# Second attention: keys made ahead, output weights folded into the value weights, softmax divided before it is turned

### What does this kernel compute?

```python
x = x + L0_xattn(layernorm(x), ctx)     # 16 heads, normed q, k, v
x = x + L0_ffn(layernorm(x))            # 8 experts, the best 2
x = x + L1_xattn(layernorm(x), ctx)     # one head:
    # q = xn @ Wq.T + bq;  k = ctx @ Wk.T + bk;  v = ctx @ Wv.T + bv
    # attended = softmax(q k^T / sqrt(128)) @ v
    # (xn + attended) @ Wo.T + bo
x = x + L1_ffn(layernorm(x))            # 64 experts, the best 8, and a shared one
```

### What does the change do?

Three things change. (1) `w_ctx` gets L1's Wv as it is, and a product ahead of the first pipeline multiplies it with Wo, so that `V1` holds ctx Wv^T Wo^T; the value bias goes through Wo into the output bias `rows[R_BO1]`. `V1` is copied by ScalarE straight from PSUM, so `qkv` is three blocks wide, and `turn_xc` waits for that copy. (2) All eight key projections run ahead of the first group, in banks `psU`, and the biased keys replace `ctxT`. (3) The softmax is divided (`normalise`) before it is turned, and xn Wo^T and p V1 are added up in one PSUM bank; `attended`, `turn_r`, `r_copy` and `attend` go.

```diff
# attention0
-                wait_free(dve, v1_kept, b, 2)
-                V.tensor_tensor(qkv[:, p, :], psA[:, 0:4 * P], g.rows[:, R_QKV:R_QKV + 4 * P], ALU.add).then_inc(qkv_ready, 1)
+                V.tensor_tensor(qkv[:, p, :], psA[:, 0:3 * P], g.rows[:, R_QKV:R_QKV + 3 * P], ALU.add).then_inc(qkv_ready, 1)
...
-                A.activation(g.V1[:, ds(b, 1), :].rearrange("p a k -> p (a k)"), qkv[:, p, 3 * P:4 * P], ACT.Copy).then_inc(v1_kept, 1)
+                A.activation(g.V1[:, ds(b, 1), :].rearrange("p a k -> p (a k)"), psA[:, 3 * P:4 * P], ACT.Copy).then_inc(v1_kept, 1)
...
+            act.wait_ge(product_done, 1)
+            A.activation(g.w_ctx[:, 3 * P:4 * P], psS[0][:, 0:P], ACT.Copy).then_inc(product_ready, 1)
...
                 wait_free(pe, qkv_ready, b, 1)
+                wait_free(pe, v1_kept, b, 1)
...
+            T.matmul(psS[0][:, 0:P], g.w_ctx[:, 3 * P:4 * P], g.w_small[:, 136:264], start=True, stop=True).then_inc(product_done, 1)
+            pe.wait_ge(product_ready, 1)
# layer1, VectorE
-            def sum_inverse(n):
+            def normalise(n):
                 dve.wait_ge(p1_ready, 4 * n + 4)
+                V.reciprocal(rden[:, :], den[:, :]).then_inc(rden_ready, 1)
                 if n > 0:
-                    dve.wait_ge(r_ready, 4 * n)
-                V.reciprocal(rden[:, :], den[:, :]).then_inc(rden_ready, 1)
+                    dve.wait_ge(p1_turned, n)
+                dve.wait_ge(rden_ready, n + 1)
+                V.tensor_tensor(pn[:, :, :], p1[:, :, :], bcast(rden[:, :].unsqueeze(2), P, LOTS, NK), ALU.mult).then_inc(pn_ready, 1)
...
-                V.scalar_tensor_tensor(r[:, j, :], psB[:, P * j:P * j + P], rden[:, j:j + 1], xn2[:, j, :], ALU.mult, ALU.add).then_inc(r_ready, 1)
...
                 if f == 0:
+                    normalise(n)
+                if f == 2:
                     p_copy(n)
-                if f == 1:
-                    sum_inverse(n)
-                if f == 2 or f == 3:
-                    attended(n, 2 * f - 4)
-                    attended(n, 2 * f - 3)
-                if f == 7:
+                if f == 5:
                     residual(n)
...
+            dve.wait_ge(bv_done, 1)
+            V.tensor_tensor(g.rows[:, R_BO1:R_BO1 + P], psW[0][:, P:2 * P], g.rows[:, R_BO1:R_BO1 + P], ALU.add).then_inc(bo1_ready, 1)
# layer1, ScalarE
                 act.wait_ge(k_done, n + 1)
-                if n > 0:
-                    act.wait_ge(s_done, n)
-                A.activation(k1T[:, :], psA[:, 0:LOTS * NK], ACT.Identity, bias=g.cols[:, BK1:BK1 + 1]).then_inc(k_ready, 1)
+                A.activation(flat(lots(g.ctxT, n)), psU[n % 3][:, 0:LOTS * NK], ACT.Identity, bias=g.cols[:, BK1:BK1 + 1]).then_inc(k_ready, 1)
...
-                A.activation(rT[:, :], psA[:, :], ACT.Copy).then_inc(rT_ready, 1)
...
-                if f == 21:
-                    k_bias(n)
...
+            act.wait_ge(bv_turned, 1)
+            A.activation(bv_cols[:, :], psW[0][:, 0:P], ACT.Copy).then_inc(bv_kept, 1)
+            for n in range(NG):
+                k_bias(n)
             xn2_copy(0)
             q_bias(0)
-            k_bias(0)
# layer1, TensorE
-                pe.wait_ge(xn2T_ready, n + 1)
-                T.matmul(psA[:, 0:LOTS * NK], wk1, flat(lots(g.ctxT, n)), start=True, stop=True).then_inc(k_done, 1)
+                if n >= 3:
+                    pe.wait_ge(k_ready, n - 2)
+                T.matmul(psU[n % 3][:, 0:LOTS * NK], wk1, flat(lots(g.ctxT, n)), start=True, stop=True).then_inc(k_done, 1)
...
-            def attend(n):
+            def out_project(n):
                 pe.wait_ge(p1T_ready, n + 1)
                 for j in range(LOTS):
-                    last = T.matmul(psB[:, P * j:P * j + P], p1T[0:NK, P * j:P * j + P], g.V1[0:NK, LOTS * n + j, :], start=True, stop=True)
-                last.then_inc(av_done, 1)
-            def turn_r(n):
-                pe.wait_ge(r_ready, 4 * n + 4)
-                for j in range(LOTS):
-                    last = T.transpose(psA[:, P * j:P * j + P], r[:, j, :], ident)
-                last.then_inc(r_turned, 1)
-            def out_project(n):
-                pe.wait_ge(rT_ready, n + 1)
-                for j in range(LOTS):
-                    last = T.matmul(psB[:, P * j:P * j + P], rT[:, P * j:P * j + P], wo1, start=True, stop=True)
+                    T.matmul(psB[:, P * j:P * j + P], xn2T[:, P * j:P * j + P], wo1, start=True, stop=False)
+                    last = T.matmul(psB[:, P * j:P * j + P], p1T[0:NK, P * j:P * j + P], g.V1[0:NK, LOTS * n + j, :], start=False, stop=True)
                 last.then_inc(o1_done, 1)
...
-                if f == 0:
+                if f == 2:
                     turn_p(n)
-                if f == 2:
-                    attend(n)
-                if f == 5:
-                    turn_r(n)
-                if f == 7:
+                if f == 4:
                     out_project(n)
...
-                if f == 20:
-                    project_k(n)
...
+            T.transpose(psW[0][:, 0:P], g.rows[:, R_QKV + 3 * P:R_QKV + 4 * P], ident).then_inc(bv_turned, 1)
+            for n in range(3):
+                project_k(n)
+            pe.wait_ge(bv_kept, 1)
+            T.matmul(psW[0][:, P:2 * P], bv_cols[:, :], wo1, start=True, stop=True).then_inc(bv_done, 1)
+            for n in range(3, NG):
+                project_k(n)
             turn_xn2(0)
             project_q(0)
-            project_k(0)
             scores(0)
```

More of the change, by code:

```diff
@@ L184, in attention0 @@
         xn, xcT = sb("xn", [P, 2, P]), sb("xcT", [P, 2, 2 * P])
-        qkv = sb("qkv", [P, 2, 4 * P])
+        qkv = sb("qkv", [P, 2, 3 * P])
         st18, mv3, ve3, rstd3, nmr3 = (sb("st18", [P, 2, 3, 6]), sb("mv3", [P, 2, 3, 2]), sb("ve3", [P, 2, 3]), sb("rstd3", [P, 2, 3]),
@@ L226, in attention0 @@
         ends, ends_ready, padded = sb("ends", [P, E0], I32), sem("ends_ready"), sem("padded")
+        product_done, product_ready = sem("product_done"), sem("product_ready")
         w0_high, w0_low, b_col_out = sem("w0_high"), sem("w0_low"), sem("b_col_out")
@@ L1006, in layer1 @@
         got, st2, mv2, ve2, rstd2 = sb("got", [P, LOTS, 2, P]), sb("st2", [P, LOTS, 6]), sb("mv2", [P, LOTS, 2]), sb("ve2", [P, LOTS]), sb("rstd2", [P, LOTS])
-        xn2, xn2T, q1T, k1T = sb("xn2", [P, LOTS, P]), sb("xn2T", [P, N]), sb("q1T", [P, N]), sb("k1T", [P, LOTS * NK])
+        xn2, xn2T, q1T = sb("xn2", [P, LOTS, P]), sb("xn2T", [P, N]), sb("q1T", [P, N])
         mx1, p1, den, rden, p1T = sb("mx1", [P, LOTS]), sb("p1", [P, LOTS, NK]), sb("den", [P, LOTS]), sb("rden", [P, LOTS]), sb("p1T", [P, N])
-        r, rT = sb("r", [P, LOTS, P]), sb("rT", [P, N])
+        pn, bv_cols = sb("pn", [P, LOTS, NK]), sb("bv_cols", [P, P])
         st3, mv3, ve3, rstd3 = sb("st3", [P, LOTS, 6]), sb("mv3_", [P, LOTS, 2]), sb("ve3_", [P, LOTS]), sb("rstd3_", [P, LOTS])
@@ L1025, in layer1 @@
                                                                             sem("q_ready"), sem("k_ready"), sem("s_done"))
-        mx1_steps, p1_ready, p1_turned, p1T_ready, av_done, rden_ready = (sem("mx1_steps"), sem("p1_ready"), sem("p1_turned"), sem("p1T_ready"),
-                                                                          sem("av_done"), sem("rden_ready"))
-        r_ready, r_turned, rT_ready, o1_done, x3_ready = sem("r_ready"), sem("r_turned"), sem("rT_ready"), sem("o1_done"), sem("x3_ready")
+        mx1_steps, p1_ready, pn_ready, p1_turned, p1T_ready, rden_ready = (sem("mx1_steps"), sem("p1_ready"), sem("pn_ready"), sem("p1_turned"),
+                                                                           sem("p1T_ready"), sem("rden_ready"))
+        o1_done, x3_ready = sem("o1_done"), sem("x3_ready")
+        bv_turned, bv_kept, bv_done, bo1_ready = sem("bv_turned"), sem("bv_kept"), sem("bv_done"), sem("bo1_ready")
         x3_stats, x3_var, x3_rstd, xn3_ready, xn3_turned, xn3T_ready = (sem("x3_stats"), sem("x3_var"), sem("x3_rstd"), sem("xn3_ready"),
@@ L1097, in add_bo @@
                 pool.wait_ge(xn2_ready, 4 * n + 4)
+                if n == 0:
+                    pool.wait_ge(bo1_ready, 1)
                 G.tensor_tensor(lots(g.X, n), lots(g.X, n), bcast(g.rows[:, R_BO1:R_BO1 + P].unsqueeze(1), P, LOTS, P), ALU.add).then_inc(bo1_added, 1)
@@ L1184, in p_copy @@
                 if n > 0:
-                    dve.wait_ge(av_done, n)
+                    dve.wait_ge(o1_done, n)
                 V.tensor_copy(p1T[0:NK, :], psA[0:NK, :]).then_inc(p1T_ready, 1)
[L1188 to L1192, removed]
-                    if n > 0:
-                        dve.wait_ge(r_turned, n)
-                V.scalar_tensor_tensor(r[:, j, :], psB[:, P * j:P * j + P], rden[:, j:j + 1], xn2[:, j, :], ALU.mult, ALU.add).then_inc(r_ready, 1)
             def residual(n):
@@ L1380, in xn2_copy @@
                 if n > 0:
-                    act.wait_ge(q_done, n)
+                    act.wait_ge(o1_done, n)
```

(39 more changed lines are left out.)

### Where does the old version spend its time?

The page is one execution under the profiler, slowest core; times in us unless marked ns, Lnnn a source line. Parts: engine busy times, 40 slices in busy tenths (PEclk is TensorE's granted clock), DMA queues, the critical chain, the costliest instruction groups (busy, mean ns, idle before and its releaser), DMA issues. The chain is left out here.

```text
span 1164.0 us, 29006 instructions
## 1 busy us (share of the span) xinstructions
PE 939.7 (81%) x8184; PEld 590.6 (51%) x8185; DVE 859.4 (74%) x2603; ACT 754.7 (65%) x1671; POOL 599.4 (51%) x701
## 2 busy tenths in 40 slices
PE   3787878787776238888887269999999999999998
PEld 1555556465554127777776144454545454545443
DVE  3799888888897656676667269787878787876754
ACT  2676666666666336566665137878787869787775
POOL 3456565656563212122121647777676767655554
PEclk9988787878786569999999569999999999999999
DMA  6111101111100022332333200001000000000000
GB/s 170 29 31 40 42 29 38 31 36 32 35 14 13 17 65 62 89 84 82 90 81 96 73 21 4 17 1 28 1 26 3 25 4 16 13 1 10 1 10 19
DMA packets 68970, 43.00 MB, mean 37 GB/s; under 512 B 13024, under 2 KB 66336, under 8 KB 68768
## 3 DMA queue, kind: packets, MB, share of 16 engines
q1 hardware_dynamic: 64800, 33.71, 10.5%
q0 software_dynamic: 4096, 8.40, 2.5%
HBM read 29.47 MB, written 12.62 MB: 36 GB/s over the span
## 5 line engine op out<-in xcount | busy, mean ns | idle before, releaser
L1111 POOL TENSOR_TENSOR hid_lo<-hid,hid_hi 128x512 f16<-128x512 f32 x192 | 238.3, 1245 | 146.6 <-ACT hid_hi L1449 143.5
L1273 DVE TENSOR_TENSOR hid<-psum,act_out 128x512 f32<-128x512 f32 x256 | 173.7, 685 | 104.4 <-ACT act_out L1442 36.9
L1442 ACT ACTIVATE act_out<-psum 128x512 f32<-128x512 f32 x256 | 152.5, 596 | 75.4 <-PE psum L1594 72.7
L1449 ACT ACTIVATE hid_hi<-hid 128x512 f16<-128x512 f32 x256 | 159.9, 625 | 16.6 <-DVE hid L1273 15.8
L888 POOL TENSOR_TENSOR hid_lo<-hid,hid_hi 128x512 f16<-128x512 f32 x40 | 46.3, 1158 | 173.0 <-ACT hid_hi L917 173.0
L859 PE MATMUL psum<-x_hi,w 128*128 128x256 f16 x320 | 88.2, 276 | 29.1 <-DVE x_lo L953 15.1
L1604 PE MATMUL psum<-CWT,sel 128*128 128x512 f16 x256 | 97.2, 380 | 1.8 <-DVE hid L1273 1.8
L1592 PE MATMUL psum<-XT_hi,W_hi 128*128 128x512 f16 x256 | 97.1, 379 | 0.0
L1612 PE MATMUL psum<-hid_hi,W_hi 128*128 128x512 f16 x256 | 97.0, 379 | 0.0
L1613 PE MATMUL psum<-hid_hi,W_lo 128*128 128x512 f16 x256 | 97.0, 379 | 0.0
L1614 PE MATMUL psum<-hid_lo,W_hi 128*128 128x512 f16 x256 | 97.0, 379 | 0.0
(11 more groups left out here) (244 smaller groups left out, 2430.0 us busy)
## 6 DMA issues: line engine op xcount, KB each, us to landing
xt<-xs SPq DMA_DIRECT2D x40, 128.0 KB, 2.2
ys<-yt SPq DMA_DIRECT2D x40, 128.0 KB, 2.8
stage<-in_w SPq DMA_DIRECT2D x40, 104.0 KB, 2.5
w<-in_w_up SPq DMA_DIRECT2D x32, 128.0 KB, 2.1
b_out<-in_b_down SPq DMA_DIRECT2D x40, 64.0 KB, 2.9
X<-in_x SPq DMA_DIRECT2D x4, 512.0 KB, 7.0
w<-in_w_down SPq DMA_DIRECT2D x32, 64.0 KB, 1.9
out_x<-res SPq DMA_DIRECT2D x8, 256.0 KB, 2.3
```

Of the source, the lines that this page charges most:

```text
L1111: G.tensor_tensor(hid_lo[:, f % BUF, :], hid[:, f % BUF, :], hid_hi[:, f % BUF, :], ALU.subtract).then_inc(low_pool_ready, 1)
L1273: V.tensor_tensor(hid[:, f % BUF, :], psW[gate_slot(i, f) % 2][:, :], act_out[:, f % 4, :], ALU.mult).then_inc(gate_used, 1)
L1442: A.activation(to, psU[f % 3][0:rows, :], ACT.Silu, scale=1 / (X_SCALE * W_SCALE)).then_inc(silu_ready, 1)
L1449: A.activation(hid_hi[:, f % BUF, :], hid[:, f % BUF, :], ACT.Copy).then_inc(high_ready, 1)
```

### What were the times without the change?

| | before |
|---|---|
| median of three runs | 1165.09 us (1162.02 to 1166.38) |
| profiled execution, its own time | 1166.14 us |
| its span | 1164.0 us |
| TensorE (PE) busy, of the span | 939.7 us, 81% |
| VectorE (DVE) | 859.4 us, 74% |
| ScalarE (ACT) | 754.7 us, 65% |
| GpSimd (POOL) | 599.4 us, 51% |
| mean granted TensorE clock | 0.893 |

### Did it help?

New time over old: 1.0108, so slower.

The change made the kernel slower: 1177.0 us as a median of four runs (1176.17 to 1179.16) against 1164.66 us of the kernel before, which was run four times now. The ratio is 1.0108, with a 95% interval of 1.0088 to 1.0128.

What follows compares the result with a forecast made beforehand. TensorE was taken as the limit in the second layer's steady part, busy 58.99 of 60 us. From 1165 us: minus 6 (steady groups), minus 5 (head), plus 1 (first attention) gives 1155 us, between 1145 and 1164.

Steps and rivals of the forecast that it cites:

- the turning must wait for V's copy: First attention: TensorE's turning of the next batch waits for the copy of V, about 0.3 us later per batch.
- the narrower VectorE add and slack take most of it: First attention: these absorb most of the turning's delay of about 0.3 us per batch, leaving 1 us charged in all.
- The strongest way to the other side: First attention: later turning stretches all 32 batches by 0.5 us, 16 us in all, ending near 1170 us; slower had 0.08.
- The 6 us in the steady groups of the second layer: Second layer's steady groups: gain counted as two thirds of 8.9 us of TensorE work removed (4.9 + 4.0).
- 1.38 us of removed work per group: Steady groups, TensorE: key projection, 0.81 us at full clock, and turning of r, about 0.57 us, are removed.
- The head: Second layer, first group's attention: key projection (1.56 us) and 3.0 us around r leave the chain; gain 4 to 5 us.
- the division costing 0.9, as estimated: Second layer's head: the division now stands ahead of the turning, costing about 1 us by estimate.
- The keys did fit into the wait for the gathered rows: Second layer's head: the eight key products should fit the stretch in which TensorE waits for the gathered rows.
- raise the clock of the head: Second layer's head: the key products possibly raise the clock in TensorE's wait for the gathered rows; counted as nothing.

### Why was the prediction wrong?

The forecast was 1155 us, a gain; measured were 1177.0 us against 1164.66, 1.08% slower. In the profiled executions 9.0 us were lost in the first attention and 6.4 in the groups of the second layer, and 2.1 us were won in that layer's head, its first group's attention. The main cause is one wait in the first attention. The value projection is copied to its place straight from PSUM, so the bank is free for turning the next batch only when ScalarE's copy is done and no longer after VectorE's add. With the copy through SBUF restored and everything else of the change kept, the first attention's last add came at 342.7 us, for 352.3 with the change and 343.3 before it, and the kernel took 1171.4 us. With the wait then put back alone, where nothing needs it, that add came at 356.9 us and the kernel took 1184.5 us.

Point by point:

- That the turning must wait for V's copy, by about 0.3 us per batch, was seen; in the batch read after the change it was 0.46 us. The failed step is the next one: "the narrower VectorE add and slack take most of it, and I charge 1 us in all". Neither took it: 9.0 us were lost at the first gather of the second layer. The wait put back alone cost 14.2 us over 32 batches, 0.44 us each. The narrower add saved next to nothing: six batches took 71.58 us with it and 71.68 without, at the same mean granted clock of 0.71. Part of the price came by the clock: at 0.78 six batches of the changed kernel took 70.29 us, where the kernel before took 68.31 at 0.77. The trace before showed, from 100 to 200 us, TensorE busy for 77.4% and VectorE for 86.9%. Between 30 and 400 us VectorE waited 13.8 us in all for the weighing (the product of softmax and values, which stands behind the turning in TensorE's order), and TensorE 41.2 us for one of VectorE's results. A loop that runs through both engines, in which a delay is paid in every turn, would explain the loss; that it was paid is shown, the loop is a reading.
- The strongest way to the other side was named rightly: the later turning stretching each batch by 0.5 us, 16 us in all. The wait alone measured 14.2 us. With a chance of 0.08 for a slower kernel it was rated too low.
- The 6 us in the steady groups of the second layer did not come; that part lost 6.4 us. TensorE's work for one group fell from 58.24 us to 57.42, but its idle time rose from 1.01 to 2.86 us. The output product was moved up in TensorE's order and the softmax's copy moved down in VectorE's, behind the division, a combining and a subtraction, and TensorE waited 1.21 us per group for it. With the output product and the residual one step later, and nothing else, that wait went from 7.3 us to 0.3 in all, the period from 60.29 to 58.81 us, and the kernel to 1168.7 us. The prediction counted the removed work and did not follow the order of the pieces that stayed.
- Even then a group gains only 0.44 us (59.25 - 58.81). The forecast counted 1.38 us of removed work per group; with that step later, TensorE's busy time for a group is 57.15 us, 1.09 less than before. Of this, 0.64 us come back as one wait for VectorE. The stretch from the turning of the normed rows to the first exponential lost the key projection and is as long as before. Before and then after the change (from and to in us, length, busy us and instructions of TensorE's matmuls, its weight loads, VectorE, ScalarE and GpSimd, then the granted clock, DMA share and GB/s):

```profile
842.39:863.13 20.74, 20.74 (x102) 10.13 (x101) 18.86 (x40) 17.93 (x29) 15.94 (x14) 1.00 0.07 17
```

```profile
852.76:873.49 20.73, 20.09 (x100) 9.77 (x99) 18.85 (x40) 17.35 (x28) 15.95 (x14) 1.00 0.06 17
```

  and inside the second stretch, from the timeline:

```profile
863.06 0.39 PE L1586 MATMUL psum<-CWT,sel 128*128 128x512 f16 x1 [0.64 <-DVE hid L1274]
```

  VectorE had as much to do there as before, and TensorE waits for its product of experts (`hid`). So the keys' removal seems to have bought idle time. No run put the keys back alone, so this is read and not shown.
- The head was forecast at 4 to 5 us and gave 2.1. Up to the residual it gave 3.2 us, with the division costing 0.9, as estimated. Another 0.9 us went there because the scores took 2.06 us at a granted clock of 0.50, where they had taken 1.12 at 1.00 (last section). Behind the residual 1 us went again, because the residual now stands ahead of the next group's combining, and the statistics wait for that.
- The keys did fit into the wait for the gathered rows. They did not raise the clock of the head, which had been counted for nothing; without them in their old place it rose later than before.

The Trainium skill bears on the main cause: "PSUM — Partial Sum Buffer", under "PSUM bank collisions raise a hardware error", says that two engines may not touch the same bank on the same partitions at once, even in different columns. No run here shows such a collision; the turning writes the first columns of the bank and the copy reads the last, and the order that this kernel gives them is the one that the rule asks for.

With V's copy through SBUF again and the output product and the residual one step later, the kernel takes 1160.28 us, 0.51% less than the kernel before (interval 0.32% to 0.70%), which took 1166.79 us beside it. That is what is left of the change when both losses are undone: a gain, but of 6.5 us and not 10.

### What carries over to other kernels?

When a buffer's release moves from one engine to another, find the engine that waits for it and follow what comes behind that wait in its order. If two busy engines already wait for each other there, charge the delay once per turn of the loop: here 0.46 us of delay cost 0.35 us per batch at the same clock, and more where the clock fell with it. When work is taken from the busiest engine, check that what is left is still fed in time: a piece moved up in one engine's order and its input moved down in another's can cost more than the piece that was removed, as 1.21 us of waiting did here against 0.82 us of work.

### What did the runs show of the hardware?

The key products ran at both clocks, and what they gained was not kept. Busy time by stretch in the kernel after (columns as above):

```profile
650.00:656.00 6.00, 5.30 (x8) 2.01 (x8) 0.00 (x0) 0.53 (x3) 3.93 (x5) 0.50 0.64 219
656.00:661.00 5.00, 4.77 (x12) 2.10 (x12) 2.19 (x8) 4.36 (x8) 3.67 (x4) 0.99 0.19 52
661.00:666.00 5.00, 0.00 (x0) 0.00 (x0) 2.40 (x13) 0.48 (x1) 1.29 (x2) 0.69 0.05 13
666.00:672.00 6.00, 4.21 (x11) 2.23 (x11) 0.53 (x4) 2.33 (x3) 4.57 (x5) 0.50 0.08 22
```

and the same products in its timeline:

```profile
650.39 5.01 PE L1517 MATMUL psum<-ctxT,w_small 128*128 128x480 f32 x6
...
656.50 4.29 PE L1517 MATMUL psum<-ctxT,w_small 128*128 128x480 f32 x10
...
666.33 1.12 PE L1505 MATMUL psum<-consts,xn 128*128 128x128 f32 x4 [5.54 <-DVE xn L1174]
```

The first three groups' keys took 1.67 us each at a granted clock of 0.50, 1.2 GHz; the last five 0.86 us each at 0.99, the level of 2.4 GHz, after TensorE had been busy nearly throughout. In the 5.54 us of idle time that followed the clock fell again, and the first group's attention ran at 0.50 throughout. Before the change it did not. There the queries and the keys kept TensorE busy from 659.18 to 662.80 us, the clock then stood at 1.00, and the scores ran at it:

```profile
663.00:666.00 3.00, 1.12 (x8) 0.97 (x8) 0.83 (x2) 2.08 (x4) 2.39 (x3) 1.00 0.23 66
```

```profile
663.65 1.12 PE L1532 MATMUL psum<-k1T,q1T 128*128 128x120 f32 x8 [0.84 <-ACT k1T L1394]
```

After the change the keys no longer stand behind the queries, and the same scores took 2.06 us at 0.50:

```profile
670.99 2.06 PE L1524 MATMUL psum<-ctxT,q1T 128*128 128x120 f32 x8 [0.78 <-ACT q1T L1388]
```

The scores of the second group went the same way, from 1.15 to 2.06 us. In the traces of the kernel with V's copy through SBUF, of the one with the output product a step later, and of the one with both, the scores took 2.06 us as well, in either group. So taking work away from TensorE left the work behind it at the lower clock; that the keys' absence is the reason is read from these rows.

The stretched VectorE instructions were not expected either: in the kernel after, a pair of combining steps took 0.60 us alone and 1.86 us beside a GpSimd subtraction. A VectorE subtraction that took 0.68 us elsewhere (at 878.53 us) took 1.57 us from 885.93 us on, and ended 0.54 us after a GpSimd subtraction that had begun before it (885.80 + 1.16 = 886.96, then 887.50). The Trainium skill, "SBUF — State Buffer", under "Who interferes with whom", says that a VectorE instruction with two SBUF inputs and a GpSimd instruction that reads SBUF exclude each other, the later one waiting for the whole of the earlier. These rows fit that; no run separated it.
